# Mask work moved behind the queries, first twelve scores without the has-a-key factor, all weight scaling on ScalarE

**Profiler page.** The page is one execution under the profiler, slowest core; times in us unless marked ns, Lnnn a source line. Parts: engine busy times, 40 slices in busy tenths (PEclk is TensorE's granted clock), DMA queues, the critical chain, the costliest instruction groups (busy, mean ns, idle before and its releaser), DMA issues.

```text
span 94.6 us, 2601 instructions; the slowest of 8 cores (91.9 to 94.6 us)
## 1 busy us (share of the span) xinstructions
PE 78.4 (83%) x1062; PEld 59.6 (63%) x1062; DVE 69.6 (74%) x151; ACT 56.1 (59%) x101; POOL 52.3 (55%) x45
## 2 busy tenths in 40 slices
PE   5950789997954988999999999985997789999930
PEld 5830657974942654666666666764776779888720
DVE  4533895899695689888998899796415868897870
ACT  5102656559971235799989998982790039995000
POOL 7412821956991470079999999999980000435000
PEclk9998557999996558999999999999999999999998
DMA  1799966799999999991635554300000000000000
GB/s 44 121 267 275 341 141 173 130 233 280 337 229 202 203 220 194 182 171 62 234 123 144 203 216 93 133 7 0 7 0 0 0 7 0 0 7 0 0 0 24
DMA packets 5492, 11.84 MB, mean 125 GB/s; under 512 B 609, under 2 KB 2881, under 8 KB 5482
## 3 DMA queue, kind: packets, MB, share of 16 engines
q1 hardware_dynamic: 5338, 11.62, 49.7%
q10 hardware_dynamic: 144, 0.07, 0.3%
HBM read 7.79 MB, written 0.06 MB: 83 GB/s over the span
## 4 chain that ended last, share of the span: by engine, by line
PE 58%; DVE 18%; DMA 12%; SPq 5%; issue 3%; ACT 0%; DVEq 0%
PE ring L492 12%; PE pv L543 12%; PE st L523 11%; DMA mask_raw<-in_mask 7%; PE st L642 6%; DMA keys<-k_pair 5%; PE ring L659 4%; SPq L266 3%; DVE max_part L761 3%; DVE any_row L704 2%; PE st L416 2%; PE pv L659 2%; PE misc L659 2%; PE misc L504 2%; DVE q_pair L731 1%
## 5 line engine op out<-in xcount | busy, mean ns | idle before, releaser
L761 DVE TENSOR_REDUCE max_part<-ring 112x1 f32<-112x512 f32 (+1 forms) x48 | 31.3, 677 | 6.1 <-PE ring L492 5.9
L371 ACT ACTIVATE probs<-st 128x896 f32<-128x896 f32 x24 | 21.8, 914 | 9.0 <-PE st L523 8.8
L492 PE MATMUL ring<-keys,qrs 121*112 121x512 f16 (+1 forms) x48 | 19.9, 428 | 1.3 <-DMA keys<-k_pair 0.7
L977 POOL TENSOR_TENSOR w_pair<-w_raw,w_pair 128x1024 f16<-128x1024 f32 x9 | 19.2, 2136 | 0.7
L543 PE MATMUL pv<-probs,v_ext 128*32 128x112 f32 (+1 forms) x384 | 14.2, 265 | 1.4 <-DVE sums L778 1.4
L523 PEld LDWEIGHTS st<-qrs,keys 121*128 121x128 f16 x192 | 12.4, 105 | 3.1 <-issue 1.1
L523 PE MATMUL st<-qrs,keys 121*128 121x112 f16 x192 | 14.3, 220 | 0.0
L975 POOL CAST w_pair<-w_raw 128x1024 f16<-128x1024 f32 x9 | 10.3, 1141 | 5.7 <-ACT w_raw L333 5.6
L543 PEld LDWEIGHTS pv<-probs,v_ext 128*32 128x32 f32 (+1 forms) x384 | 8.6, 109 | 5.2 <-issue 3.1
L981 POOL TENSOR_TENSOR hid_pair<-hid,hid_pair 128x448 f16<-128x448 f32 x3 | 3.4, 1148 | 12.4 <-DVE hid_pair L880 12.4
L492 PEld LDWEIGHTS ring<-keys,qrs 121*112 121x112 f16 x48 | 6.5, 137 | 6.0 <-DVE max_part L761 2.3
(11 more groups left out here) (129 smaller groups left out, 112.3 us busy)
## 6 DMA issues: line engine op xcount, KB each, us to landing
w_raw<-in_w SPq DMA_DIRECT2D x9, 512.0 KB, 4.6
keys<-k_pair SPq DMA_DIRECT2D x4, 375.0 KB, 7.9
keys<-k_pair SPq DMA_DIRECT2D x8, 128.0 KB, 3.0
mask_raw<-in_mask SPq DMA_DIRECT2D x2, 375.0 KB, 6.0
ctx_in<-in_ctx SPq DMA_DIRECT2D x1, 750.0 KB, 8.7
keys<-keys SPq DMA_DIRECT2D x1, 750.0 KB, 14.6
ctx_in<-in_ctx SPq DMA_DIRECT2D x2, 256.0 KB, 5.4
keys<-k_pair SPq DMA_DIRECT2D x4, 119.0 KB, 5.0
```

Source lines behind the costliest of these rows:

```text
L371: nc.scalar.activation(probs[:, u % NPROB, :, :], st[:, u % 2, :, 0:UW], ACT.Exp).then_inc(s["exps_done"], 1)
L492: nc.tensor.matmul(ring[0:QW, g % 2, 0:width(c)], qrs[0:ROWS, b, p, :, :].rearrange("r h q -> r (h q)"), keys[0:ROWS, b, p, chunk(c)], sta ...
L761: nc.vector.tensor_reduce(max_part[:, b * PAIRS + p, c:c + 1], ring[0:QW, g % 2, 0:width(c)], AX.X, ALU.max).then_inc(s["max_read"], 1)
L977: nc.gpsimd.tensor_tensor(w_pair[:, e, :, 1, :], w, w_pair[:, e, :, 0, :], ALU.subtract).then_inc(s["w_split"], 1)
```

**Timings so far.**

- median of 3 runs: 96.48 us (96.36 to 96.75)
- time of the profiled execution: 96.47 us
- its span, slowest core: 94.6 us (the 8 cores: 91.9 to 94.6)
- busy: PE, VectorE, ScalarE, GpSimd: 78.4, 69.6, 56.1, 52.3 us
- chain that ended last: PE 58%, DVE 18%, DMA 12%, SPq 5%, issue 3%

**Computes.**

```python
q = query @ qw.T + qb;  k = key @ kw.T + kb;  v = value @ vw.T + vb
scores = jnp.einsum('bhqd,bhkd->bhqk', qh * scale, kh)
scores = jnp.where(mask[:, None] == 0, jnp.float32(-1000000000.0), scores)
probs = jax.nn.softmax(scores, axis=-1)
out = jnp.einsum('bhqk,bhkd->bhqd', probs, vh)
...
x = x + jnp.tanh(g_xattn[0]) * xattn(layernorm(x), ctx_1024, ctx_1024, mask, ...)
x = x + jnp.tanh(g_ffn[0]) * ffn(layernorm(x), ...)   # 8 experts + 1 shared, up, gelu, down
```

**Patch.** Seven things are done. (1) On VectorE the making of the mask rows of sequence 0 moves behind the query steps. (2) The counts of masked keys become rows on ScalarE (`make_any_row`), as counts that are compared with 1500 later, instead of a VectorE comparison. (3) The queries of the first twelve score chunks are multiplied by the constant pattern `halves` alone; the factor multiplies their maxima (`weigh_max`) and, after chunk 11 has been made, the queries again (`qrs_weighed`). (4) On ScalarE the key and query stores come ahead of the count of masked keys, and one value store behind the first `copy_max`. (5) Two steps of `beside` are done ahead of the first chunk, then one per chunk. (6) TensorE has five more filler matmuls after the first transpose, and its four fillers before the first unit move to another bank. (7) ScalarE scales all nine weight tiles, after units 0, 2, 4, ..., 16; before, it scaled seven, after units 3, 5, ..., 15, and VectorE the last two.

```diff
--- before.py
+++ after.py
@@ -53,8 +53,8 @@
 RSQRT_SEED = float(0x5f375a86 - 0x40000000 - 0x00400000)
 EPS = 1e-5
 LO_BY_POOL = (1, 3, 5)
-SCALE_AFTER = (3, 5, 7, 9, 11, 13, 15)
-BESIDE_TWICE = (0, 7, 8, 9)
+SCALE_AFTER = (0, 2, 4, 6, 8, 10, 12, 14, 16)
+BESIDE_AHEAD = 2
 NPROB = 3
 NDOWN = 4
 LAG = 3
@@ -88,7 +88,7 @@
     spread = (row[:, None] == den[None]).astype(np.float32)
     skip = np.insert(np.eye(S, dtype=np.float32), QSPLIT, 0.0, axis=0)
     row_mask = np.zeros((P, S), np.float32)
-    row_mask[MROW:ROWS] = NK * skip
+    row_mask[MROW:ROWS] = skip
     halves = np.zeros((P, 2, S), np.float16)
     for h in range(2):
 
@@ -151,7 +151,7 @@
         qrs = sb("qrs", [P, B, PAIRS, 2, S], F16)
         mask_raw = sb("mask_raw", [P, B, NK], I32)
         masked = sb("masked", [P, B])
-        any_row = sb("any_row", [P, B, S], F16)
+        any_row = sb("any_row", [P, B, 2, S], F16)
         any_key = sb("any_key", [P, B, 2, S], F16)
         ctx_in = sb("ctx_in", [P, B, KPAD])
         k_raw = sb("k_raw", [P, NK])
...
@@ -304,8 +304,6 @@
                 nc.scalar.activation(k_pair[:, 0, 0, chunk(c)], k0_bank[c][:, 0:width(c)], ACT.Identity,
                                      bias=k_bias).then_inc(s["k_hi_made"], 1)
 
-            act.wait_ge(s["first_loaded"], 16)
-            store_k0_hi(0)
             def store_v(b, c):
                 act.wait_ge(s["v_made"], NCH * b + c + 1)
                 act.wait_ge(s["v_set"], 2)
@@ -327,6 +325,14 @@
                 nc.scalar.activation(keys[MROW:ROWS, b, p, 0:NK], keys[MROW:ROWS, b, 0, 0:NK], ACT.Copy,
                                      accum_out=masked[MROW:ROWS, b:b + 1]).then_inc(s["mask_counted"], 1)
 
+            def make_any_row(b):
+
+                act.wait_ge(s["mask_counted"], b + 1)
+                act.wait_ge(s["early_loaded"], 16)
+                nc.scalar.activation(any_row[MROW:ROWS, b, :, :],
+                                     row_mask[MROW:ROWS, :].unsqueeze(1).to_broadcast([NR, 2, S]), ACT.Copy,
+                                     scale=masked[MROW:ROWS, b:b + 1]).then_inc(s["any_row_done"], 1)
+
             def scale_weights(e):
                 act.wait_ge(w_loaded[e % STAGED], 16 * (e // STAGED + 1))
                 w = w_raw[:, e % STAGED, :, :].rearrange("p m n -> p (m n)")
@@ -339,17 +345,21 @@
                                          ring[MROW * side:MROW * (side + 1), f, 0:2 * T].rearrange("r (p t) -> r p t", p=2),
                                          ACT.Copy).then_inc(s["queries_stored"], 1)
 
-            count_masked(0, HP - 1)
+            act.wait_ge(s["first_loaded"], 16)
+            store_k0_hi(0)
             store_k0_hi(1)
             store_queries(0)
+            store_k0_hi(2)
             store_queries(1)
-            store_k0_hi(2)
+            count_masked(0, HP - 1)
+            make_any_row(0)
             for c in range(NCH):
                 store_v(0, c)
             for c in range(NCH):
                 store_k1(c)
             count_masked(1, 1)
-            for c in range(NCH):
+            make_any_row(1)
+            for c in range(NCH - 1):
                 store_v(1, c)
             nc.scalar.activation(tanh_g[:, :], gates[0:T, :], ACT.Tanh).then_inc(s["gates_tanh"], 1)
 
@@ -361,7 +371,9 @@
                     qrs[ONEROW:ONEROW + 1, b, HP * f:HP * f + HP, :, :].rearrange("r p h q -> r (p h q)"),
                     misc[ONEROW:ONEROW + 1, 0:UW], ACT.Copy).then_inc(s["max_copied"], 1)
 
+            act.wait_ge(s["qrs_weighed"], 1)
             copy_max(0)
+            store_v(1, NCH - 1)
             for u in range(2 * B * UNITS):
                 if u % UNITS == UNITS - 1 and u + 1 < 2 * B * UNITS:
                     copy_max(u // UNITS + 1)
@@ -425,7 +437,10 @@
                     pe.wait_ge(s["ones_set"], 1)
                 else:
                     pe.wait_ge(s["any_done"], b)
-                nc.tensor.matmul(pv[:, 0:S], ones_h[MROW:ROWS, :], any_row[MROW:ROWS, b, :],
+                if b == 0:
+                    nc.tensor.matmul(pv[0:QW, S:S + 1], any_row[MROW:ROWS, b, :, :].rearrange("r h q -> r (h q)"),
+                                     ones_h[MROW:ROWS, 0:1], start=True, stop=True)
+                nc.tensor.matmul(pv[:, 0:S], ones_h[MROW:ROWS, :], any_row[MROW:ROWS, b, 0, :],
                                  start=True, stop=True).then_inc(s["any_spread"], 1)
 
             def fold_bias():
@@ -443,6 +458,7 @@
             pe.wait_ge(s["early_loaded"], 16)
             pe.wait_ge(s["ln_done"], 1)
             nc.tensor.transpose(st[:, 0, 0, 0:T], xn[:, :], ident[0:T, 0:T]).then_inc(s["ln_turned"], 1)
+            keep_clock(5)
             pe.wait_ge(s["ln_copied"], 1)
             nc.tensor.matmul(st[:, 0, 1, 0:T], w_q, xnT[:, :], start=True, stop=True).then_inc(s["q_made"], 1)
             pe.wait_ge(ctx0_loaded[1], 16)
@@ -462,7 +478,6 @@
             make_k(0, 2, k0_bank[2])
             pe.wait_ge(s["ctx_pad_set"], 1)
             pe.wait_ge(s["wv_loaded"], 16)
-            spread_any(0)
             make_v(0, 0)
 
             def score_chunk(g):
@@ -483,6 +498,8 @@
                     pe.wait_ge(k1_placed, 64)
                     pe.wait_ge(mask1_copied, 1)
                     pe.wait_ge(s["mask_counted"], B)
+                if g == 0:
+                    pe.wait_ge(s["queries_stored"], 2)
                 if g == 1:
                     pe.wait_ge(s["queries_stored"], 4)
                 if g == HP - 1:
@@ -494,10 +511,11 @@
 
             def turn_max(k):
 
-                pe.wait_ge(s["max_merged"], k + 1)
+                pe.wait_ge(s["max_reduced"], k + 1)
                 if k == 0:
                     pe.wait_ge(s["k1_stored"], 2)
                     pe.wait_ge(s["ident_made"], 1)
+                    pe.wait_ge(s["max_weighed"], 1)
                 else:
                     pe.wait_ge(s["max_copied"], k)
                 for p in range(HP):
@@ -512,8 +530,11 @@
                 if jj == 0:
                     pe.wait_ge(s["max_copied"], k + 1)
                 if u == 0:
+                    pe.wait_ge(s["qrs_weighed"], 1)
                     pe.wait_ge(s["key_pad_set"], 1)
                     pe.wait_ge(s["k1_stored"], 3)
+                    pe.wait_ge(s["v_stored"], NCH + 1)
+                if u == 1:
                     pe.wait_ge(s["v_stored"], NCH * B)
                 if u >= 2:
                     pe.wait_ge(s["exps_done"], u - 1)
@@ -586,17 +607,19 @@
                         pe.wait_ge(s["k1_stored"], 1)
                     make_v(1, c, (i % 2,))
 
-            i = 0
+            for i in range(BESIDE_AHEAD):
+                beside(i)
             for g in range(HALF_CHUNKS + 2):
                 score_chunk(g)
-                while i < min(g + 1 + sum(at <= g for at in BESIDE_TWICE), 2 * (2 * NCH + 2)):
-                    beside(i)
-                    i += 1
-                if g == HALF_CHUNKS - 1:
+                beside(g + BESIDE_AHEAD)
+                if g == HP - 1:
+                    spread_any(0)
+                if g == HALF_CHUNKS:
                     turn_max(0)
-                    spread_any(1)
-            pe.wait_ge(s["v_stored"], NCH * B)
-            keep_clock(4, st[:, 1, 1, :])
+            pe.wait_ge(s["any_done"], 1)
+            pe.wait_ge(s["max_weighed"], 1)
+            keep_clock(4, pv)
+            spread_any(1)
             g = HALF_CHUNKS + 2
             for u in range(2 * B * UNITS):
                 score_tiles(u)
@@ -698,21 +721,12 @@
             dve.wait_ge(s["x_loaded"], 16)
             layer_norm(s["ln_step"]).then_inc(s["ln_done"], 1)
 
-            def make_any_row(b):
-
-                dve.wait_ge(s["mask_counted"], b + 1)
-                nc.vector.tensor_scalar(any_row[MROW:ROWS, b, :], row_mask[MROW:ROWS, :], masked[MROW:ROWS, b:b + 1],
-                                        None, ALU.is_gt).then_inc(s["any_row_done"], 1)
-
             def make_any(b):
                 dve.wait_ge(s["any_spread"], b + 1)
                 nc.vector.scalar_tensor_tensor(out=any_key[:, b, :, :],
-                                               in0=pv[:, 0:S].unsqueeze(1).to_broadcast([P, 2, S]), scalar=1.0,
-                                               in1=halves, op0=ALU.min, op1=ALU.mult).then_inc(s["any_done"], 1)
-
-            dve.wait_ge(mask_loaded[0], 16)
-            nc.vector.tensor_scalar(keys[MROW:P, 0, 0, 0:NK], mask_raw[MROW:P, 0, :], 0.0, None,
-                                    ALU.is_equal).then_inc(s["mask0_made"], 1)
+                                               in0=pv[:, 0:S].unsqueeze(1).to_broadcast([P, 2, S]),
+                                               scalar=float(NK), in1=halves, op0=ALU.is_lt, op1=ALU.mult).then_inc(s["any_done"], 1)
+
             dve.wait_ge(s["ln_turned"], 1)
             nc.vector.tensor_copy(xnT[:, :], st[:, 0, 0, 0:T]).then_inc(s["ln_copied"], 1)
 
@@ -732,26 +746,25 @@
             dve.wait_ge(s["q_hi_done"], 1)
```

(67 more changed lines are left out.)

**Forecast.** VectorE and the transfers were taken to bound the kernel where the change acts. Terms +0.2 (exponential 9 later), +0.5 (lower clock) and -1.3 (back) summed to -0.6 us, giving 95.9 us, range 93.8 to 98.2.

**Outcome.** The kernel now needs 2.9% more time.

The changed kernel takes 98.94 us (median of 4 runs, 98.85 to 101.83), against 96.42 us for the kernel before on the same chips: slower by a factor of 1.029, 95% interval [1.020, 1.038]. The profiled execution has a span of 97.0 us on its slowest core (93.8 to 97.0 over the cores), where that of before had 94.6 us.

A forecast was written before the change was run, and what follows sets the result against it.

The forecast's parts named there:

- the mechanism: ScalarE in program order: scaling after units 0, 2, 4, 6 makes exponential 7 wait for weight tile 3.
- the front: Start of the kernel: VectorE's 3.17 us idle for the mask and 2.00 us any_row; most of the gain not reaching the end.
- the slow side: Weight tile 3 lands at 47.3 us as before, kernel takes 98.5 us; chance of over 0.5% slower 0.35.
- the landing of tile 3: Weight load before the fourth scaling: lands at 44.3 us instead of 47.3 us if earlier key transfers use idle DMA share.
- the lower clock: TensorE after standing idle in the wait for tile 3: a lower clock, charged at 0.5 us.
- the gain at the back: End of the kernel: two VectorE scalings disappear, one of 2.27 us delaying head sums while TensorE idles 1.37 us; -1.3 us.
- the first exponential 3 to 4 us sooner: Front, ScalarE: query path first, has-a-key factor out of the first score's wait, any_row on ScalarE; start 3 to 4 us sooner.
- +0.2: ScalarE, exponential 9: starts at 48.2 us after tile 3, two scalings and two exponentials, 0.2 us later than before.

**Why the prediction was wrong.**

**The main cause.** The changed kernel is 2.9% slower because ScalarE now multiplies the expert weight tiles after units 0, 2, 4, 6, and so on (a unit is one step of the second pass, with one exponential on ScalarE), in the same in-order program as the exponentials, and reaches tile 3 before it has landed. It waits 2.41 to 4.91 us in each of the eight cores, TensorE runs out of exponentials, and in four of the cores its clock then falls to the half level for a while. With the new scaling alone put into the old kernel, it took 99.75 us (ratio to the kernel before 1.037 [1.031, 1.043]); with the old scaling put back into the new kernel, the ratio was 0.989 [0.982, 0.995]. With only the last six scalings of the new kernel moved behind the landings of their tiles, it was 0.979 [0.974, 0.983].

**Named rightly: the mechanism, and that it swallows the front.** The prediction said that the fourth scaling would wait for tile 3 and that most of any gain at the front would end there. It also named the slow side, a landing as late as before, with 98.5 us; 98.94 us was measured. Its range ended at 98.2 us, below the time that it named itself. In the rows of ScalarE exponential 7 stood behind the waiting scaling, and TensorE got it only afterwards. The Trainium skill, page "Perfetto Trace Analysis", section "Tensor Engine Instruction (MATMUL, LD_WEIGHTS)", calls ScalarE, VectorE and GpSimd "strict FIFO". The trace agrees.

**The step that failed: the landing of tile 3, put at 44.3 us.** It was reasoned that key transfers issued earlier would use idle DMA share ahead of 19 us and so bring the landing forward by 3 us. No core had the tile that early: its scaling began at 44.42 to 48.34 us, on the slowest core at 45.95 us, and the median landing of the cores moved from 45.65 to 45.2 us only. On the slowest cores the last key transfers of sequence 0 were indeed issued at 15.5 us instead of 16.6 us, and the first two weight tiles at 18.6 us instead of 19.7 us. But tile 3 is issued behind the keys of sequence 1, and their split is done by GpSimd, which in program order first waits for the has-a-key factor. The change makes that factor later (19.7 us instead of 15.7 us on the slowest cores): GpSimd waits 5.74 to 11.18 us for it, its split starts at a median of 24.0 us instead of 21.7 us, and tile 3 is issued at 31.9 us instead of 29.9 us. The forecast moved a landing on the ground of shares of DMA, without following its issue.

How far this alone goes is seen on the core with the latest landing. Its scaling began at 48.34 us, its clock stayed at 1.00 behind the wait, and its span is 96.9 us, against 97.0 us on the slowest core. So even without any fall of the clock behind the wait this execution would have been no shorter than that. On this core the first score chunks took 0.63 us each, against 0.38 us on the slowest core, after TensorE had stood idle for 3.12 us; then the factor, the split (27.5 us) and the issue of tile 3 (35.3 us) were all late. The trace shows this order of events, and no run tests it.

**Mis-sized: the lower clock, put at 0.5 us.** From the start of the tile 3 scaling to the end of the core it is 48.6 to 48.7 us in the four cores whose granted clock stayed at 1.00, and 50.0 to 51.1 us in the four with 0.57 to 0.76: 1.4 to 2.5 us. TensorE had stood idle for 1.25 to 1.64 us in the first four and 2.20 to 3.38 us in the others. With 56 filler matmuls in the gap the clock held in all eight cores, and the same stretch was 48.6 to 49.5 us after waits as long. Beside cores of that run with waits of the same length, the clock's part is 0.5 to 1.3 us on three of the four cores and 1.8 us on the slowest; the rest may belong to the longer wait. The kernel with the fillers took 99.82 us all the same (ratio to the kernel before 1.025 [1.018, 1.032]): in it tile 3 was issued and landed later, its scaling beginning at a median of 46.6 us instead of 45.3 us.

**Nearly right: the gain at the back, put at 1.3 us.** Nine scalings on ScalarE behind the landings took 95.40 us, against 96.60 us with the last two on VectorE: 1.2 us by medians of four and ten executions. From the start of the tile 3 scaling to the end of the core the median is 44.9 instead of 45.8 us, 0.9 us. The wait of TensorE for the head sums, 1.09 to 1.38 us in the eight cores with the two scalings on VectorE, is gone.

**The sum again, on the slowest core.** Exponential 9 starts at 49.45 us instead of 47.97 us, +1.5. From there to the end the old core needs 46.6 us; the core of the new run that landed last but kept its clock needs 45.1 us (exponential 9 at 51.84 us, end at 96.9 us), -1.6. About 1 us of this is the gain at the back; where the rest comes from was not traced. The core with the fallen clock needs 2.5 us more than that one. Together +2.4 us, which is the difference of the spans, 97.0 - 94.6; it must be, as the three terms are parts of these two spans. The forecast had +0.2, -1.3 and +0.5, so the landing was 1.3 us off, the clock 2.0 us, and the back 0.3 us the other way.

**Missed as well: the first exponential 3 to 4 us sooner.** It starts at a median of 31.6 us, before 31.25 us. The two waits that were removed came back elsewhere: VectorE's copy of the mask went from 0.94 to 2.02 us and its making of the second mask from 1.11 to 2.91 us, each begun within a 2.7 us copy on GpSimd and ended 0.8 us behind it, and TensorE then waited 0.93 us for a maximum (2.01 to 2.67 us on the seven other cores, and on five of these the next score chunk took 0.65 us instead of 0.41 us). Before, two other steps were caught so, the 1.21 us cast of the queries and the 2.00 us any_row, each of which ended within 0.1 us of the end of a copy. The Trainium skill, page "GPSIMD Engine Reference", section "1. Specifications", has GpSimd's SBUF interfaces "Shared with VectorE", with contention for VectorE instructions in a 2-port mode or with two SBUF inputs. The trace agrees, in that the same steps are short without a GpSimd copy beside them and long with one. No run moved these copies, so that this is the cause is read from the overlap alone.

**Left open.** All of the change but the scaling gave 1.1% by the ratio ([0.982, 0.995]), but nothing by the medians (96.60 against 96.28 us), so that it is a gain at all is weakly shown. In the traces the first exponential is no earlier there; the stretch from it to the tile 3 scaling is 15.2 us instead of 15.5 us in the median of the cores. Which part of the change gives this was not tried. Loading tile 3 ahead of the mask broadcast gave 98.73 us (one of four executions 97.13 us): the tile was then scaled without a wait, but tile 4, now behind the broadcast, held ScalarE up to 4.69 us.

**What to carry to other kernels.**

An instruction that waits for a transfer must not stand ahead of work on which another engine lives. Before moving such a step earlier in an in-order program, put its new time beside the landing of its own load in the old trace, on every core, and follow the issue of that load back through whatever it waits for, here to GpSimd and a factor that the change itself made later. Here reordering two of the loads only moved the wait from one tile to the next; a later use cost nothing, and moving six scalings turned a ratio of 1.029 into 0.979. An idle stretch of TensorE can cost twice, for itself and for the clock behind it: in the stage of units it did here after gaps of 2.20 us and more, and not after 1.64 us and less.

**What the runs showed of the hardware that was not expected.**

The granted clock split the eight cores of a single run. After 1.25, 1.28, 1.36 and 1.64 us of idle time it stayed at 1.00; on the cores with 2.20, 2.63, 2.87 and 3.38 us it was 0.72, 0.72, 0.76 and 0.57 over the stretch 46 to 52 us. With 56 filler matmuls (3.29 us) ahead of unit 9 it was 1.00 in all eight. On the three cores with 2.20 to 2.87 us the first matmuls behind the gap still ran at full speed (16 of one kind in 0.59 to 0.62 us), and the same 16 took 0.97 to 0.98 us one unit later. And a 512 KB load that took 4.6 us from issue to landing in the median of the nine tiles of the old kernel took 13.9 us behind a backlog of a 750 KB broadcast and the key transfers.
